# Half of the plain rows moved from ScalarE to GpSimd, and the expert weights centred in two parts

## The chip, the core and the metric

The kernel runs on one core of a Trainium2 chip. The metric is the time of one execution in microseconds of device time, the median of three runs. A core has five engines that are used here: TensorE (PE in the rows; its weight loads stand as PEld), VectorE (DVE), ScalarE (ACT), GpSimd (POOL), and SyncE (SP), which issues DMAs. Each engine works through its own list of instructions in the order in which they were written, and engines wait for each other through semaphores. Nothing is reordered at run time: an instruction that waits holds up all that stands behind it on its engine.

## What is computed

The input is 32 sequences of 250 x 64. Five stages follow, each with a residual (`h = h + stage(layernorm(h))` after the first), on 32 x 235 tokens of width 128:

```
h = tok(x)                              # three patch convolutions, averaged, plus positions
h = h + ssm(layernorm(h))               # diagonal state space, a scan in time
h = h + ffn(layernorm(h))               # one of 16 experts for each sequence
h = h + attn(layernorm(h))              # gated linear attention: s = a*s + k v^T
# the last stage, a switch layer over tokens, on x = layernorm(h):
logits = x @ switch_w.T + switch_b
probs  = softmax(logits); route_probs = max(probs); routes = argmax(probs)
pos    = running count of the token within its expert
keep   = pos < capacity                 # capacity = int(1.2 * 7520 / 16) = 564
y      = buf[routes, pos] @ expert_w[routes].T + expert_b[routes]
h      = h + where(keep, y, x) * route_probs
```

The last stage is what the change is about. A token that finds no place in its expert gets `h + x * route_probs`. In the kernel that value is written for **every** token first (the *plain rows*), and the tokens that have a place are written over later.

## The kernel before

The 32 sequences form 16 units of two sequences (470 tokens, held as four tiles of 128 tokens, `NT = 4`). There are three stretches.

**The first loop** (0 to about 190 us) does the convolutions and the scan, unit by unit.

**The second loop**, `second(u)` on each engine for u = 0 to 19 (about 190 to 450 us), is a software pipeline over units. In step u the engines work on unit u (the per-sequence expert layer, then the normalisation `u3t`), unit w = u-1 (the projections q, k, a, v), unit v_ = u-2 (the levels of the attention, which grow from blocks of 1 to blocks of 64), unit y = u-3 (the attention's output and the router) and unit z = u-4 (the ranks of tokens within experts, the scatter of rows to their slots in HBM, and the plain rows). The orders that the change touches are these.

- ScalarE in step u: copy `u3` (L884), copies of `h` (L892, L893), two plain rows tiles (L899, tiles 0 and 1), the sigmoid of `a` (L903), a table load (L905), `q` (L909), the router's 1/std (L871, L876 for unit y), `k` (L915), **two more plain rows tiles (L919, tiles 2 and 3)**, then the 1/std of unit u (L871, L875, L876; `rstd3`), then `u3t` (L927) which waits for VectorE's `ln_shift`, and copies for the attention, with `v` last (L953).
- VectorE in step u: levels of the attention (`products` L1252, `grow_q` L1260, `grow_k` L1266, `merge` L1277), with router steps written between them. `ln_shift` (L1381) waits for `rstd3`. The last router instruction, L1436, makes `r_gain`; `r_gain` and `r_lift` are the scale and the bias of the plain rows, and it raises the semaphore `prob_ready`. At the start of the next step L1252, L1260 and L1266 do the level of size 1, and `den` (L1321) waits for TensorE's attention output (L680).
- GpSimd, `body(u)`: `h2c` (L432; it waits for `v`), `seen` (L439; it waits for the rank matmuls), the slot numbers (L443 to L455), four indirect DMAs that scatter the rows `pay` to their slots (L461), and then four scalings for the expert layer of unit u+2 (L419 on 235 columns, L421 on 128, twice).
- SyncE stores the plain rows of a unit (`store_plain`, L340, L341) when `plain_ready` says that all four tiles are there.

**The tail** (about 450 us to the end): when the last rows have landed in their slots (semaphore `sent0`), SyncE loads the slots of one expert after another (the first 128 rows of expert 0 by a DMA of their own, the `lead`). TensorE first centres the expert weights (four matmuls of 512 columns at L768, into banks 0 to 3; ScalarE copies each to `wexp_c`, L961), then turns the rows (L804 and L807 for expert 0, L779 for the others), ScalarE copies them to `ut` (L975, L977, L966), TensorE multiplies by `wexp_c` (L810, L813, L786), VectorE finishes the rows, and GpSimd scatters them to the output by 72 indirect DMAs (L482, L489).

The wait ahead of the centring, and the one behind it, are these:

```
pe.wait_ge(s[f"sent{(U - 1) % PAYS}"], 16 * NT * len(range((U - 1) % PAYS, U, PAYS)))
for c in range(4):
    pe.matmul(bk[c], const("center"), wexp[:, 4 * c:4 * c + 4, :]...).then_inc(s["wexp_mm"], 1)
...
pe.wait_ge(s["wexp_ready"], 4)
```

## Time and profile before

| | |
|---|---|
| median of 3 runs | 574.41 us (574.29 to 576.59) |
| the profiled execution | 572.6 us, of which its span in the trace is 570.7 us |
| PE busy | 421.4 us (74%) |
| DVE busy | 401.6 us (70%) |
| ACT busy | 281.4 us (49%) |
| POOL busy | 251.9 us (44%) |

The shares are means over three stretches with different limits. In the second loop VectorE's busy share is nine tenths or more in nearly every slice and ScalarE's is eight, while GpSimd's is four to seven; from about 475 us on GpSimd is the only engine that is busy throughout.

All rows below are of this one profiled execution. Times are microseconds from the start of its span. In rows of the timeline the columns are start, duration, engine, line, operation, output and inputs, shapes and count, and in brackets how long the engine sat idle before it and what released it; a count over 1 joins neighbours of the same line.

### The profile page before, as it was taken

To read this page: it belongs to the slowest core of one execution; us is meant where nothing else is said; L and a number is where in the kernel's file an instruction comes from. 1 tells how busy PE (TensorE), PEld (TensorE's weight loads), DVE (VectorE), ACT (ScalarE), POOL (GpSimd) and SP (SyncE) were. 2 spreads that over 40 slices of the span, in tenths; PEclk is the share of its full clock that TensorE was granted. 3 is DMA by queue.
4 is the path that set the end of the run, shared out by engine and by line. 5 is a ranking of instruction groups with operands and counts; after the bars stand their busy time and mean duration, and the time that the engine had idled before them with its cause. 6 is when DMAs were issued, how large, how long until landed. Compare 5 with 4: busy or idle time off the path is not lost.

```text
span 570.7 us, 14456 instructions
## 1 busy us (share of the span) xinstructions
PE 421.4 (74%) x5258; PEld 303.5 (53%) x5258; DVE 401.6 (70%) x1567; ACT 281.4 (49%) x634; POOL 251.9 (44%) x370
## 2 busy tenths in 40 slices
PE   1899999999998679898988888889884157454200
PEld 0666665666664356666766666666654127353100
DVE  5967666577666468999999999999987419453500
ACT  1132333423323588878888888888973223111000
POOL 5001101111050222557576676674445517777773
PEclk9899999999999999989999999999996679856655
DMA  5043112121120000011111111111010155111000
GB/s 181 18 165 93 46 55 85 47 92 47 47 65 1 10 16 16 21 28 46 46 40 40 39 40 38 40 37 28 27 27 25 34 165 193 45 32 39 11 16 1
DMA packets 26870, 29.14 MB, mean 51 GB/s; under 512 B 5303, under 2 KB 21541, under 8 KB 26544
## 3 DMA queue, kind: packets, MB, share of 16 engines
q1 hardware_dynamic: 22016, 23.37, 13.4%
q0 software_dynamic: 4352, 4.47, 2.7%
q8 instruction: 42, 0.69, 0.5%
q10 hardware_dynamic: 432, 0.38, 0.2%
q14 instruction: 28, 0.23, 0.1%
HBM read 15.06 MB, written 17.69 MB: 57 GB/s over the span
## 4 chain that ended last, share of the span: by engine, by line
PE 36%; DVE 23%; ACT 16%; POOL 11%; issue 11%; DMA 2%; DVEq 0%; POOLq 0%
POOL out L482 9%; PE pair L524 4%; PE pair L624 4%; PE pair L584 3%; DVE state L1205 3%; PE pair L577 3%; ACT L905 3%; PE pair L633 3%; PE pair L596 2%; PE pair L614 2%; PE pair L588 2%; PE pair L755 2%; ACT std L854 2%; ACT rstd L857 2%; ACT plain L899 2%
## 5 line engine op out<-in xcount | busy, mean ns | idle before, releaser
L461 POOL DMA_INDIRECT slots<-pay,slot x64 | 74.8, 1168 | 23.5 <-issue 13.1
L407 POOL TENSOR_TENSOR qs<-xin 128x248 f32<-128x248 f32 x16 | 12.3, 766 | 135.4 <-DMA xin<-in_x 135.4
L482 POOL DMA_INDIRECT out<-res,u x56 | 54.9, 980 | 29.7 <-issue 15.8
L624 PEld LDWEIGHTS pair<-qs,k 128*32 128x32 f32 x2560 | 30.4, 113 | 54.7 <-DVE near L1277 52.4
L419 POOL TENSOR_SCALAR h<-h,gbias 128x235 f32<-128x235 f32 x32 | 31.1, 973 | 53.2 <-DMA wsel<-in_we 47.3
L624 PE MATMUL pair<-qs,k 128*32 128x32 f32 x2560 | 39.8, 200 | 17.0 <-DVE near L1277 16.3
L666 PE MATMUL pair<-u,wqka 128*128 128x470 f32 x96 | 49.8, 603 | 1.5 <-ACT u L884 1.5
L1260 DVE TENSOR_TENSOR qs<-qs,prod 128x256 f32<-128x256 f32 x96 | 39.1, 407 | 5.9 <-PE pair L624 3.8
L786 PE MATMUL pair<-wexp_c,ut 128*128 128x128 f32 x120 | 21.7, 337 | 26.0 <-DVE res L1447 26.0
L518 PE MATMUL pair<-xin,plain 128*128 128x236 f32 x128 | 30.2, 381 | 12.7 <-DVE plain L1056 12.7
L1266 DVE TENSOR_TENSOR k<-k,prod 128x256 f32<-128x256 f32 x96 | 39.0, 406 | 0.0
L839 ACT ACTIVATE sq<-pair 128x470 f32<-128x470 f32 x16 | 9.0, 563 | 58.3 <-PE pair L572 58.3
L786 PEld LDWEIGHTS pair<-wexp_c,ut 128*128 128x128 f32 x120 | 18.9, 240 | 29.5 <-issue 27.9
L524 PEld LDWEIGHTS pair<-qs,wconv 128*128 128x128 f32 x128 | 25.5, 199 | 13.9 <-issue 12.9
L531 PE MATMUL pair<-qs,wconv 128*128 128x234 f32 x128 | 32.6, 359 | 0.0
L518 PEld LDWEIGHTS pair<-xin,plain 128*128 128x128 f32 x128 | 24.9, 198 | 14.3 <-DVE plain L1056 12.7
L524 PE MATMUL pair<-qs,wconv 128*128 128x236 f32 x128 | 32.0, 375 | 0.0
L633 PE MATMUL pair<-qs,k 128*32 128x32 f32 (+1 forms) x384 | 18.6, 211 | 16.9 <-DVE near L1277 12.6
L531 PEld LDWEIGHTS pair<-qs,wconv 128*128 128x128 f32 x128 | 24.2, 189 | 12.6 <-issue 11.9
L1447 DVE SCALAR_TENSOR_TENSOR res<-pair,u 128x128 f32<-128x128 f32 x52 | 14.6, 343 | 22.8 <-DMA out<-res,u 21.9
L927 ACT ACTIVATE u3t<-h,ln_shift,ln_rstd 128x128 f32<-128x128 f32 x64 | 26.4, 482 | 4.9 <-DVE ln_shift L1381 4.9
L843 ACT ACTIVATE sq<-pair 128x470 f32<-128x470 f32 x16 | 9.0, 562 | 40.0 <-PE pair L584 40.0
(275 smaller groups left out, 1216.3 us busy)
## 6 DMA issues: line engine op xcount, KB each, us to landing
slots<-empty SPq DMA_DIRECT2D x12, 393.0 KB, 3.6
xin<-in_x SPq DMA_DIRECT2D x15, 248.0 KB, 2.9
u<-slots SPq DMA_DIRECT2D x13, 262.0 KB, 4.0
wsel<-in_we SPq DMA_DIRECT2D x32, 64.0 KB, 1.9
out<-plain SPq DMA_DIRECT2D x16, 128.0 KB
out<-plain SPq DMA_DIRECT2D x16, 107.0 KB
wexp<-in_wexp SPq DMA_DIRECT2D x1, 1024.0 KB, 4.9
bexp<-in_bexp SPq DMA_DIRECT2D x1, 1024.0 KB, 6.9
```

What stands on the lines that cost most here:

```text
L419: pool.tensor_scalar(own, own, gbias[:, at:at + 1], None, ALU.add)
L461: pool.indirect_dma_start(out=slots, out_offset=bass.IndirectOffsetOnAxis(ap=slot[z % PAYS][:, m:m + 1], axis=0), in_=pay[z % PAYS][:, m, ...
L482: pool.indirect_dma_start(out=out, out_offset=bass.IndirectOffsetOnAxis(ap=rows[e][:, m, P + 2:P + 3].bitcast(I32), axis=0), in_=res[e % R ...
L518: mm = pe.matmul(psD[:, 0:BU * LE].rearrange("p (b t) -> p b t", b=BU), wdiff[:, j, :], xin[par][:, :, 1, 2 * j:2 * j + LE], start=(j == 0 ...
L524: mm = pe.matmul(psA[:, 0:BU * LE].rearrange("p (b t) -> p b t", b=BU), wconv[:, 2 * j, :], sums[par][:, 0, :, 2 * j:2 * j + LE], start=(j ...
L531: mm = pe.matmul(psO[:, 0:BU * LO].rearrange("p (b t) -> p b t", b=BU), wconv[:, 2 * j + 1, :], sums[par][:, 1, :, 2 * j:2 * j + LO], star ...
L624: mm = pe.matmul(near_at(n, b)[32 * g:32 * g + 32, m * 32:m * 32 + 32], kk[:, at:at + 32], qq[:, at:at + 32], start=True, stop=True)
L633: mm = pe.matmul(far_ps[at:at + size, 0, c + size:c + 2 * size], kk[:, c:c + size], qq[:, c + size:c + 2 * size], start=True, stop=True)
L666: pe.matmul(two(bk[bank][:, 0:W]), wqka[:, i, :], u3[wp][:, :, 0:L], start=True, stop=True)\
L786: mm = pe.matmul(bk[6 + e % 2][:, m * P:(m + 1) * P], ut[e % 2][:, m, :], wexp_c[:, e, :], start=True, stop=True)
L1260: tt(qr, qr, tl.to_broadcast(shape), ALU.mult)
L1266: last = tt(kl, kl, tr.to_broadcast(shape), ALU.mult)
```

## The change

Three edits.

1. On ScalarE the two activations of L919 (plain tiles 2 and 3 of unit z) go. GpSimd computes these tiles instead, by two `tensor_scalar` instructions (multiply by `r_gain`, add `r_lift`, 128x128 each) at the head of `body(u)`, ahead of `h2c`. They wait for `prob_ready` and for the store that used the buffer before. A new semaphore, `plain_half`, says that they are done; SyncE's store and VectorE's next `r_lift` wait for it too. `plain_ready` now rises with ScalarE's first two tiles.
2. On TensorE the wait for `sent0` stands between the second and the third of the four centring matmuls, so the first two need only the end of the second loop.
3. The wait for all four copies of `wexp_c` behind them is replaced: two copies are waited for ahead of L807, four behind the wait for the first expert's result (`res_part`). The semaphore `bias_parts` is folded into `fold_dve` to make room; that wait is met at the same point.

```diff
             def store_plain(k, par):
                 need(sp, "plain_ready", u + 1)
+                need(sp, "plain_half", u + 1)
...
             def body(u, par):
+                if live(z):
+                    need(pool, "prob_ready", z + 1)
+                    if live(z, 2):
+                        dma_slot(pool, "plain_out", z, zp)
+                    for m in range(NT // 2, NT):
+                        ph = pool.tensor_scalar(plain[zp][:, m, :], pay[z % PAYS][:, m, 0:P], r0["gain"][:, m:m + 1],
+                                                r0["lift"][:, m:m + 1], ALU.mult, ALU.add)
+                    ph.then_inc(s["plain_half"], 1)
                 if live(v_):
...
-            pe.wait_ge(s[f"sent{(U - 1) % PAYS}"], 16 * NT * len(range((U - 1) % PAYS, U, PAYS)))
             for c in range(4):
+                if c == 2:
+                    pe.wait_ge(s[f"sent{(U - 1) % PAYS}"], 16 * NT * len(range((U - 1) % PAYS, U, PAYS)))
                 pe.matmul(bk[c], const("center"), wexp[:, 4 * c:4 * c + 4, :].rearrange("p e f -> p (e f)"),
                           start=True, stop=True).then_inc(s["wexp_mm"], 1)
...
-            pe.wait_ge(s["wexp_ready"], 4)
...
             pe.wait_ge(s["rows_in0"], 16)
+            pe.wait_ge(s["wexp_ready"], 2)
...
                     pe.wait_ge(s["res_part"], 1)
+                    pe.wait_ge(s["wexp_ready"], 4)
...
                     for m in range(NT // 2):
-                        act.activation(plain[zp][:, m, :], pay[z % PAYS][:, m, 0:P], ACT.Identity,
+                        pl = act.activation(plain[zp][:, m, :], pay[z % PAYS][:, m, 0:P], ACT.Identity,
                                             scale=r0["gain"][:, m:m + 1], bias=r0["lift"][:, m:m + 1])
+                    pl.then_inc(s["plain_ready"], 1)
...
-                if live(z):
-                    for m in range(NT // 2, NT):
-                        pl = act.activation(plain[zp][:, m, :], pay[z % PAYS][:, m, 0:P], ACT.Identity,
-                                            scale=r0["gain"][:, m:m + 1], bias=r0["lift"][:, m:m + 1])
-                    pl.then_inc(s["plain_ready"], 1)
...
                     need(dve, "plain_ready", y)
+                    need(dve, "plain_half", y)
```

ScalarE in the middle of a step of the second loop, before (`plain` are the plain rows, `ln_rstd` the 1/std; the semaphores waited for are in brackets):

```order
L909 ACTIVATE q<-pair,cols 128x2x235 [waits q_mm]
L871 ACTIVATE ln_log<-ln_agg,eps 128x4 [waits agg4]
L876 ACTIVATE ln_rstd<-ln_log 128x4 [waits log4]
L915 ACTIVATE k<-pair,cols 128x2x235 [waits k_mm]
L919 ACTIVATE plain<-pay,r_lift,r_gain 128x128 x2
L871 ACTIVATE ln_log<-ln_agg,eps 128x4 [waits agg3]
L875 ACTIVATE std<-ln_log 128x4 [waits h2c_ready,log3]
L876 ACTIVATE ln_rstd<-ln_log 128x4
```

And now, with the new kernel's line numbers:

```order
L922 ACTIVATE q<-pair,cols 128x2x235 [waits q_mm]
L883 ACTIVATE ln_log<-ln_agg,eps 128x4 [waits agg4]
L888 ACTIVATE ln_rstd<-ln_log 128x4 [waits log4]
L928 ACTIVATE k<-pair,cols 128x2x235 [waits k_mm]
L883 ACTIVATE ln_log<-ln_agg,eps 128x4 [waits agg3]
L887 ACTIVATE std<-ln_log 128x4 [waits h2c_ready,log3]
L888 ACTIVATE ln_rstd<-ln_log 128x4
```

The two plain tiles between `k` and the statistics of unit u are gone.

GpSimd where one body ends and the next begins, before:

```order
L419 TENSOR_SCALAR h<-h,gbias 128x235
L421 TENSOR_SCALAR wsel<-wsel,gate_sc 128x128
L432 TENSOR_TENSOR h2c<-v,std 128x64 [waits r_dve,rstd3,v_ready]
L439 TENSOR_TENSOR seen<-seen,onehot 128x64 [waits seen_ready,ranks]
L443 TENSOR_SCALAR pay<-cst 128x4 [waits h3]
L447 TENSOR_SCALAR r_over<-r_rank 128x4 [waits base_ready,rank_ready]
```

And now:

```order
L420 TENSOR_SCALAR h<-h,gbias 128x235
L422 TENSOR_SCALAR wsel<-wsel,gate_sc 128x128
L434 TENSOR_SCALAR plain<-pay,r_gain,r_lift 128x128 [waits plain_out1,prob_ready]
L434 TENSOR_SCALAR plain<-pay,r_gain,r_lift 128x128
L442 TENSOR_TENSOR h2c<-v,std 128x64 [waits r_dve,rstd3,v_ready]
L449 TENSOR_TENSOR seen<-seen,onehot 128x64 [waits seen_ready,ranks]
L453 TENSOR_SCALAR pay<-cst 128x4 [waits h3]
L457 TENSOR_SCALAR r_over<-r_rank 128x4 [waits base_ready,rank_ready]
```

Two plain tiles, with their waits, stand in front of `h2c`, `seen` and the slot numbers.

TensorE at the start of the tail, before (`u` are the rows loaded from the slots):

```order
L736 MATMUL pair<-seen,ones_bf 128x64 x4
L768 MATMUL pair<-wexp,cst 128x512 [waits ranked,grown,sent0,v_ready,a_ready]
L768 MATMUL pair<-wexp,cst 128x512 x3
L804 MATMUL pair<-cst,u 128x128 [waits wexp_ready,h2_ready,lead,u3_ready,h3]
L807 MATMUL pair<-cst,u 128x128 [waits rows_in0]
L807 MATMUL pair<-cst,u 128x128 x2
L810 MATMUL pair<-wexp_c,ut 128x128 [waits lead]
```

And now:

```order
L746 MATMUL pair<-seen,ones_bf 128x64 x4
L779 MATMUL pair<-wexp,cst 128x512 [waits grown,ranked,v_ready,a_ready]
L779 MATMUL pair<-wexp,cst 128x512
L779 MATMUL pair<-wexp,cst 128x512 [waits sent0]
L779 MATMUL pair<-wexp,cst 128x512
L814 MATMUL pair<-cst,u 128x128 [waits h2_ready,lead,u3_ready,h3]
L818 MATMUL pair<-cst,u 128x128 [waits wexp_ready,rows_in0]
L818 MATMUL pair<-cst,u 128x128 x2
L821 MATMUL pair<-wexp_c,ut 128x128 [waits lead]
```

The instructions stand in the same order; two waits have moved.

## Rows read from the trace of the kernel before

**Rows 1.** Chain that ended last, 342 to 374 us: start, duration, piece

```profile
349.20 0.48 ACT plain L919
...
350.23 0.42 DVE ln_shift L1381
```

**Rows 2.** Waits of DVE, 236 to 425 us: total us, times, longest

```profile
DVE ln_shift L1381 <- ACT ln_rstd L876: 4.3, 12, 0.5
DVE den L1321 <- PE pair L680: 2.9, 11, 0.3
```

**Rows 3.** Timeline of ACT and DVE around one `ln_shift`

```profile
348.81 0.87 ACT L919 ACTIVATE plain<-pay,r_lift,r_gain 128x128 f32<-128x128 f32 x2
348.56 0.38 DVE L1286 BATCH_NORM_AGGREGATE ln_agg<-ln_stats 128x2 f32<-128x6 f32 x4
349.30 0.42 DVE L1266 TENSOR_TENSOR k<-k,prod 128x256 f32<-128x256 f32 x1
350.23 0.42 DVE L1381 SCALAR_TENSOR_TENSOR ln_shift<-ln_agg,ln_rstd 128x4 f32<-128x4 f32 x1 [0.51 <-ACT ln_rstd L876]
```

**Rows 4.** Line L421: count, min/median/max ns, first and last start

```profile
L421 POOL TENSOR_SCALAR wsel<-wsel,gate_sc x32: 597/607/1142, 163.9 to 382.5; 128x128 f32<-128x128 f32 x32
```

**Rows 5.** Timeline of POOL and DVE, GpSimd's scalings beside VectorE's router steps

```profile
350.12 0.93 POOL L419 TENSOR_SCALAR h<-h,gbias 128x235 f32<-128x235 f32 x1
351.61 0.93 POOL L419 TENSOR_SCALAR h<-h,gbias 128x235 f32<-128x235 f32 x1
351.79 0.77 DVE L1260 TENSOR_TENSOR qs<-qs,prod 128x256 f32<-128x256 f32 x1
...
353.24 0.68 DVE L1420 TENSOR_TENSOR qs<-q,a 128x512 f32<-128x512 f32 x1
```

**Rows 6.** Timeline of DVE, the same router steps with GpSimd idle

```profile
394.47 0.16 DVE L1381 SCALAR_TENSOR_TENSOR ln_shift<-ln_agg,ln_rstd 128x4 f32<-128x4 f32 x1 [0.35 <-ACT ln_rstd L876]
396.62 0.68 DVE L1420 TENSOR_TENSOR qs<-q,a 128x512 f32<-128x512 f32 x1
```

**Rows 7.** Timeline of DVE and POOL where one step ends and the next begins

```profile
354.86 0.16 DVE L1436 TENSOR_SCALAR r_gain<-pay 128x4 f32<-128x4 f32 x1
355.26 0.41 DVE L1252 TENSOR_TENSOR prod<-a 128x256 f32<-128x256 f32 x1
...
356.52 0.29 POOL L432 TENSOR_TENSOR h2c<-v,std 128x64 f32<-128x64 f32 x1 [3.11 <-ACT v L953]
356.95 0.16 DVE L1321 TENSOR_SCALAR den<-pair 128x4 f32<-128x4 f32 x1 [0.26 <-PE pair L680]
```

**Rows 8.** Timeline of the start of the tail, all engines

```profile
450.15 0.30 POOL L439 TENSOR_TENSOR seen<-seen,onehot 128x64 bf16<-128x64 bf16 x1 [2.64 <-PE pair L736]
450.19 0.28 DVE L1436 TENSOR_SCALAR r_gain<-pay 128x4 f32<-128x4 f32 x1
461.39 5.15 PE L768 MATMUL pair<-wexp,cst 128*128 128x512 f32 x8 [11.34 <-DMA slots<-pay,slot]
461.82 0.34 SPq L367 DMA_DIRECT2D u<-slots  x1
464.86 0.58 ACT L961 COPY wexp_c<-pair 128x512 f32<-128x512 f32 x1 [0.81 <-PE pair L768]
467.42 0.30 PE L804 MATMUL pair<-cst,u 128*128 128x128 f32 x1 [0.87 <-ACT wexp_c L961]
467.75 0.27 ACT L975 COPY ut<-pair 128x128 f32<-128x128 f32 x1 [0.59 <-PE pair L804]
471.64 0.97 POOL L482 DMA_INDIRECT out<-res,u  x1 [1.06 <-DVE res L1485]
```

**Rows 9.** DMA issues, 440 to 480 us: KB each, median us from issue to landing

```profile
u<-slots SPq DMA_DIRECT2D x1, 65.5 KB, 1.8
```

**Rows 10.** Stretches: length, each engine's busy us, PEclk (granted clock), DMA share, GB/s

```profile
461.40:464.40 3.00, 3.00 (x4) 1.44 (x5) 0.00 (x0) 0.58 (x1) 0.00 (x0) 0.50 0.40 108
467.40:471.60 4.20, 3.58 (x26) 2.93 (x27) 2.45 (x8) 1.94 (x6) 0.97 (x1) 1.00 1.03 319
```

More of the change, by code:

```diff
@@ L222, in bass_audio_tower_kernel @@
             cen2 sq2_ready var2 std2_ready rstd2_ready u2_ready msum_ready
-            bias_parts gate_pe gate_read gate_dve gate_act pick_ready wsel0 wsel1
+            plain_half gate_pe gate_read gate_dve gate_act pick_ready wsel0 wsel1
             wsel_scaled h2T h2_ready stats3 agg3 log3 rstd3 u3_normed u3T u3_ready
@@ L706, in second @@
                     need(pe, "q_ready", w + 1)
-                    need(pe, "bias_parts", 1)
+                    need(pe, "fold_dve", 4)
                     for half in (1, 0):
@@ L1125, in bias_parts @@
                 then(dve.tensor_copy(lo, bvr[64:65, 1, :]))
-                dve.tensor_copy(bvp[:, 1, :], bvp[:, 0, :]).then_inc(s["bias_parts"], 1)
+                dve.tensor_copy(bvp[:, 1, :], bvp[:, 0, :]).then_inc(s["fold_dve"], 1)
             def gate_read(half, piece):
```

## The prediction

> **What bounds the kernel now.** I read the chain of waits first. In the second loop it runs through ScalarE from the copies of `h` to the 1/std of unit u, with the plain tiles of L919 in it; then it changes to VectorE's `ln_shift` [rows 1]. The list of VectorE's waits says the same from the other side: 4.3 us in 12 waits, 0.36 us each, are for ScalarE's 1/std, and 2.9 us in 11, 0.26 us each, are for TensorE's attention output (L680) ahead of `den` [rows 2]. The twelve are the steps u = 4 to 15, just those in which ScalarE does both L919 and a 1/std of unit u. VectorE waits for hardly anything else there, so a step is two chains of nearly equal length: ScalarE ahead of `ln_shift`, VectorE and TensorE behind it. In the tail the indirect DMAs of GpSimd set the pace from the second one on, at 471.64 [rows 8]; what comes ahead of that one moves the end, and what comes behind it does not.
>
> **ScalarE loses L919.** Two activations, 0.87 us together [rows 3], leave the path from `k` to `ln_shift`. VectorE can use only what it waited. In the step shown it had ended L1266 at 349.30 + 0.42 = 349.72 and started `ln_shift` at 350.23 after an idle 0.51 [rows 3]. Does something else come late then? The other input of the 1/std, VectorE's aggregate L1286, ends at 348.56 + 0.38 = 348.94, about when `k` ends (L919 started behind it at 348.81); the statistics would then finish about 0.87 us earlier than they did, and VectorE would be free only 0.51 us earlier. So VectorE's own work is next, and the gain is the wait: 0.36 us x 12 = 4.3 us at most. The other 0.5 us a step become idle time of ScalarE.
>
> **GpSimd gains two instructions a unit, 32 in all.** Their price: the nearest row is L421, the same 128x128 with one multiply by a column, 0.61 us at the median [rows 4]. The new form has a second column and an add, which no row shows; the longest L421, 1.14 us, is my upper end and 0.61 the lower, and I take 0.61, since shape and engine are the same. So 1.2 us per unit for two. Where do they lie? `prob_ready` rises with L1436, which ends at 354.86 + 0.16 = 355.02; `h2c` started at 356.52, after GpSimd had been idle for 3.11 us [rows 7]. That gap has 1.5 us left behind `prob_ready`, so GpSimd itself pays nothing at 0.61, and up to 0.8 us a step at 1.14; what waits for it behind (`seen`, the slots, the scalings for unit u+2) is used a step later or in the late part of the same step, so this is covered. If the cover were gone, ScalarE's statistics would wait for `h2c`; they stand far into the step, behind `k`. The store of the plain rows is released earlier, when ScalarE has its first two tiles; SyncE has nothing late behind it. The extra wait for `plain_half` on VectorE is long met.
>
> **What it costs VectorE.** The two new instructions run while VectorE does the level of size 1 (L1252 at 355.26, then L1260 and L1266), instructions that read two tiles of SBUF [rows 7]. Rows show what this does elsewhere. With GpSimd idle, VectorE takes 0.16 us for `ln_shift` and 396.62 - 394.47 = 2.15 us from there to L1420 [rows 6]. With four of GpSimd's scalings beside it `ln_shift` takes 0.42 us [rows 3], a later L1260 0.77 us under the scaling of 351.61 against about 0.41 for that shape, and the stretch 353.24 - 350.23 = 3.01 us [rows 3, 5]. So four scalings cost VectorE 0.86 us. By number, two would cost 0.43; by time (two of 0.61 us, against about 3.1 us for two of 0.93 and two of 0.61), 0.34. I take 0.35. The ends are 0 (VectorE always comes first, and GpSimd waits) and 1.22 (VectorE stands still for both). Of this, 0.26 us a step lies under the wait for L680 [rows 2], so 0.09 us is paid.
>
> The Trainium skill, page "SBUF — State Buffer", section "Who interferes with whom", says that a VectorE instruction with two SBUF inputs contends with a GpSimd instruction that reads SBUF, and that the one that comes second is blocked until the first has finished. By that rule both new instructions could stop VectorE for their whole length, the end of 1.22. The trace agrees only in part: `ln_shift` was held 0.26 us beside a scaling of 0.93 us [rows 3, 5], not for its whole length.
>
> Sum for the loop: 12 x (0.36 - 0.09) = 3.2 us gained, less 0.09 us in each of the three or four later steps that have plain rows but no 1/std, about 0.3: **2.9 us**.
>
> **The tail: a delay.** In the last body GpSimd's `seen` started at 450.15, when the ranks were there, while `prob_ready` comes at 450.19 + 0.28 = 450.47 [rows 8]. The two new instructions start then and end at about 450.47 + 1.22 + 0.1 = 451.79; `seen`, the slot numbers, the scatter and its landing follow unchanged, 451.79 - 450.15 = 1.6 us later. At 1.14 us an instruction it is 2.7 us.
>
> **The tail: a gain.** Before, TensorE started centring at 461.39 when the last rows had landed, worked 5.15 us on it, then waited 0.87 us for the last copy and turned the first rows at 467.42; ScalarE's copy of these started at 467.75, 6.36 us behind the landing [rows 8]. The first rows of expert 0 had been there much sooner: issued at 461.82 [rows 8], landed 1.8 us later [rows 9]. Now two matmuls and two copies are done while GpSimd scatters. Behind the landing come two: the second copy of that stretch started 464.86 - 461.39 = 3.47 us after it and took 0.58 [rows 8], then ScalarE is free for the rows, at about 4.1 us. That saves 6.36 - 4.1 = 2.27 us, so **0.6 us net** after the delay. But half of the warming-up goes too. The first 3.0 us of the centring ran at a granted clock of 0.50 (1.2 GHz), and the first experts at 1.00 (2.4 GHz) [rows 10]. Now the first rows come about 3.3 us behind the start of the two late matmuls, so some of the work ahead of the second scatter, 3.58 us of TensorE in that stretch [rows 10], may run at half the clock. Most of that is not on the path; I charge 0.3 us and bound it by 0 and 1.5. The tail then gives 0.3 us, between a gain of 0.6 and a loss of 2 (1.14 us an instruction and the slow clock).
>
> **Sum.** 2.9 + 0.3 = 3.2 us. The profiled execution, 572.6 us of which 570.7 are span, would become 569.4, with a span of 567.5; it lies 1.8 us below the median of the runs, and the same difference on 574.41 gives **571.2 us**.
>
> **The rivals.**
>
> *The wait only changes its name.* If the two instructions cost VectorE about 0.6 us (each holds it once), 0.6 - 0.26 = 0.34 us a step takes nearly all of the 0.36: the loop gives nothing, `ln_shift` no longer waits, and `den` comes late instead. With 0.3 us lost in later steps and the tail between +0.6 and -2: 573.8 to 577, middle 574.7. For it: three instructions with two SBUF inputs stand in a row just there. Against it: the 0.34 to 0.43 that four scalings bear out.
>
> *VectorE stands still for both.* Then 1.22 - 0.26 = 0.96 us a step is paid against 0.36: a loss of 0.60 x 12 + 0.96 x 3 = 10 us, 584 us. It decides from a cost of 0.62 us a step; halfway, at 0.9 us, the loss is 0.28 x 12 + 0.64 x 3 = 5.3 us, 580. This is what the page's rule gives, and what an instruction of 1.14 us would give.
>
> *More than forecast.* GpSimd's scalings come about 0.3 us later and VectorE's router steps 0.3 us earlier, so part of the 0.86 us moves behind L1420, where VectorE has the 0.26 us to spare. With the cost at 0.26 or less the loop gives 4.3 us and perhaps 1 us more, with 0.6 from the tail: 568.5 to 569.5.
>
> That ScalarE's shorter list brings nothing, because VectorE is bound by itself, is excluded by the twelve waits.
>
> **How the numbers follow.** Forecast 0.48, changed wait 0.30, stands still 0.12, more than forecast 0.10. About 0.5%, 2.9 us, is what a measurement can tell: below 571.5 is faster, above 577.3 slower. Since 571.2 lies near the line, I count 0.40 of the forecast's 0.48 as faster and 0.08 as the same, and 0.01 of the changed wait as slower: faster 0.50, same 0.37, slower 0.13. The range reaches from 568.7 (more than forecast) to 576.5 (nearly all of the changed wait), and leaves out the standstill.
>
> **What would show it.** Right: `ln_shift` no longer waits for ScalarE; L1252 and L1260 at the head of a step are longer, by some 0.35 us together; `den` waits less for L680; the two new instructions take 0.6 to 0.9 us each and `h2c` starts within 0.4 us of `v`; steps shorter by a quarter of a microsecond; the last rows land 1.6 us later against the last `prob_ready`, and the first rows of expert 0 are copied about 4.1 us behind it. Wrong: new instructions of over 1 us, a head of the step (L1436 to `den`) that grows by more than 0.4 us, or a clock of 0.50 through the first two experts.

## The result

The changed kernel takes 565.43 us (median; 564.37 to 566.9), the kernel before 575.5 us beside it (574.29 to 576.79): a ratio of 0.984, with a 95% interval of 0.981 to 0.988 (the two medians alone would give 0.9825). The profiled execution took 564.37 us, 562.5 of them span. It is faster, as forecast, but by about three times the forecast amount: 569.4 us was predicted for the profiled execution, which went 5.0 us below that. For the median the forecast was 571.2 us, in a range from 568.7 to 576.5, and the measured median lies 3.3 us below that range.

The page of after, its first lines, the shares of the chain of waits, and the group of the new instructions (line, engine, operation, tiles, count | busy us, mean ns | idle us ahead):

```profile
span 562.5 us, 14487 instructions
...
PE 421.7 (75%) x5258; PEld 303.5 (54%) x5258; DVE 402.6 (72%) x1567; ACT 270.6 (48%) x602; POOL 273.0 (49%) x402
...
DVE 32%; PE 25%; POOL 18%; issue 15%; ACT 5%; DMA 2%; SPq 0%; POOLq 0%; DVEq 0%
...
L434 POOL TENSOR_SCALAR plain<-pay,r_gain,r_lift 128x128 f32<-128x128 f32 x32 | 20.8, 653 | 28.2 <-DVE r_gain L1445 28.2
```

ScalarE holds 5% of the chain (16% before). To see where the time went I cut the span of each kernel at the starts of the same instructions: `ln_shift` of unit 0, the last `r_gain`, the first and the last scatter of the last unit's slots, SyncE's first load of expert rows, and the second output scatter. Distances in us (the stretch between the two slot scatters is 3.94 to 3.97 in all of them; the kernels behind the first two are those of the experiments further down):

| kernel | loop: `ln_shift` 0 to last `r_gain` | to first slot scatter | last slot scatter to row load | row load to second output scatter | span |
|---|---|---|---|---|---|
| before | 255.67 | 2.33 | 5.35 | 9.83 | 570.7 |
| after | 249.65 | 3.55 | 2.16 | 8.10 | 562.5 |
| GpSimd part alone | 251.69 | 3.55 | 2.15 | 11.35 | 565.8 |
| centring part alone | 256.06 | 2.34 | 5.31 | 8.07 | 568.9 |
| ScalarE does all four early | 257.10 | 2.33 | 3.88 | 11.27 | 572.9 |
| before, store split | 255.46 | 2.33 | 2.10 | 11.67 | 570.3 |
| after, store split | 250.97 | 3.56 | 2.11 | 8.22 | 562.3 |
| after, ScalarE padded | 255.26 | 3.55 | 2.17 | 8.23 | 567.1 |
| after, GpSimd's tiles doubled | 253.40 | 4.28 | 2.18 | 8.26 | 565.5 |
| after, tiles behind `h2c` | 246.38 | 3.55 | 2.13 | 8.06 | 558.5 |
| after, centring early | 251.89 | 3.55 | 2.12 | 8.20 | 563.1 |
| after, centring early and kept busy | 249.82 | 3.54 | 2.10 | 7.12 | 559.6 |
| both of the best | 252.47 | 3.56 | 2.12 | 7.47 | 564.9 |

Ahead of this, after reaches `ln_shift` of unit 0 1.5 us later than before (196.0 against 194.5), in code that is the same; the kernels vary between 194.0 and 196.0 there. So: 1.5 later, 6.0 from the loop, 1.2 lost to the delay of the slots, 3.2 gained ahead of the row loads, 1.7 gained in the centring, 8.2 us in all. From the second output scatter to the last one it is 89.7 to 90.1 us in all of them, as the prediction had it.

**The loop.** Waits of VectorE in after, 236 to 425 us (total us, times, longest), to be set beside [rows 2]:

```profile
DVE den L1329 <- PE pair L690: 1.6, 7, 0.3
DVE qs L1268 <- PE pair L634: 1.1, 3, 0.6
DVE near L1308 <- PE pair L634: 0.5, 1, 0.5
```

`ln_shift` is gone from the list, and `den` waits less, not more. VectorE in after around one `ln_shift` and at the head of the next step, the places of [rows 3] and [rows 7]:

```profile
347.45 0.42 DVE L1274 TENSOR_TENSOR k<-k,prod 128x256 f32<-128x256 f32 x1
347.79 0.16 DVE L1389 SCALAR_TENSOR_TENSOR ln_shift<-ln_agg,ln_rstd 128x4 f32<-128x4 f32 x1
...
350.57 0.68 DVE L1428 TENSOR_TENSOR qs<-q,a 128x512 f32<-128x512 f32 x1
...
352.24 0.16 DVE L1445 TENSOR_SCALAR r_gain<-pay 128x4 f32<-128x4 f32 x1
352.64 0.42 DVE L1260 TENSOR_TENSOR prod<-a 128x256 f32<-128x256 f32 x1
353.10 0.42 DVE L1268 TENSOR_TENSOR qs<-qs,a 128x256 f32<-128x256 f32 x1
353.43 0.42 DVE L1274 TENSOR_TENSOR k<-k,a 128x256 f32<-128x256 f32 x1
354.23 0.16 DVE L1329 TENSOR_SCALAR den<-pair 128x4 f32<-128x4 f32 x1 [0.17 <-PE pair L690]
```

Two things stand here that the prediction did not have. First, `ln_shift` starts at 347.79, while the level ahead of it ends at 347.45 + 0.42 = 347.87: 0.08 us *before* it. An instruction of VectorE that waits for nothing starts inside its predecessor (0.08 us is the median of all neighbours in before between 236 and 425 us); so a wait shown as 0.36 us was worth 0.44. Second, the three long instructions at the head of the step take 0.42 us each, as before [rows 7], with GpSimd's new pair beside them. It is not so in every step. In the step of 394.9, where the pair runs from 394.87 to 395.91, two of them take longer:

```profile
395.03 0.56 DVE L1260 TENSOR_TENSOR prod<-a 128x256 f32<-128x256 f32 x1
395.64 0.58 DVE L1268 TENSOR_TENSOR qs<-qs,a 128x256 f32<-128x256 f32 x1
```

In the steps of units 4 to 15 these 36 instructions take 16.4 us in all, against 15.3 in before: 0.09 us a step, while the waits for `den` fell by 1.3 us. The pair itself, in GpSimd's timeline of the step first shown:

```profile
352.50 1.59 POOL L434 TENSOR_SCALAR plain<-pay,r_gain,r_lift 128x128 f32<-128x128 f32 x2 [0.79 <-DVE r_gain L1445]
354.06 0.29 POOL L442 TENSOR_TENSOR h2c<-v,std 128x64 f32<-128x64 f32 x1
```

It is 1.59 us for two here. All 32 of that line (min/median/max ns):

```profile
L434 POOL TENSOR_SCALAR plain<-pay,r_gain,r_lift x32: 432/704/978, 236.0 to 446.4; 128x128 f32<-128x128 f32 x32
```

The shortest is 432 ns, and the last two, which run when VectorE is done, take 0.88 us together (the row of 445.93 below): so some 0.44 us is the price of one by itself, less than L421 [rows 4]. Beside VectorE's long instructions it is mostly GpSimd that is held, here although its pair starts at 352.50, ahead of L1260 at 352.64.

**The tail.** The timeline of before, SyncE's stores of plain rows and GpSimd's last scatter (the row loads follow at 461.82 [rows 8]):

```profile
448.45 0.38 SPq L340 DMA_DIRECT2D out<-plain  x1
448.87 0.33 SPq L341 DMA_DIRECT2D out<-plain  x1
452.18 0.75 SPq L340 DMA_DIRECT2D out<-plain  x1
452.98 0.36 SPq L341 DMA_DIRECT2D out<-plain  x1
...
456.46 0.97 POOL L461 DMA_INDIRECT slots<-pay,slot  x1 [0.30 <-issue]
```

And of after, from the last pair of GpSimd's tiles on:

```profile
445.93 0.88 POOL L434 TENSOR_SCALAR plain<-pay,r_gain,r_lift 128x128 f32<-128x128 f32 x2 [1.46 <-DVE r_gain L1445]
...
446.89 0.38 SPq L341 DMA_DIRECT2D out<-plain  x1
447.31 0.33 SPq L342 DMA_DIRECT2D out<-plain  x1
...
449.20 1.09 POOL L471 DMA_INDIRECT slots<-pay,slot  x1 [0.58 <-POOL slot L465]
...
453.14 0.97 POOL L471 DMA_INDIRECT slots<-pay,slot  x1 [0.30 <-issue]
455.30 0.34 SPq L368 DMA_DIRECT2D u<-slots  x1
455.33 3.78 PE L779 MATMUL pair<-wexp,cst 128*128 128x512 f32 x4 [5.71 <-DMA slots<-pay,slot]
```

In after the last store goes out 1.9 us ahead of the first scatter, and the loads follow 2.16 us behind the last one. In before two units' stores go out within 4.5 us of each other, the 107 rows of the later one at 452.98, half a microsecond behind the first scatter (452.52), and the loads come 5.36 us behind the last scatter. What the DMA engines did in before meanwhile, 456.4 to 461.7 us (queue: packets, MB, share of 16 engines):

```profile
q1 hardware_dynamic: 202, 0.10, 6.4%
```

6.4% of 16 engines is one engine, busy the whole time: 0.10 MB in 202 packets of 512 B. These are the packets of the second store of a unit, which takes the 107 rows of the second half tile (214 pieces); its semaphore had its last increment at 461.67, and that of the slot scatters only at 461.26, 4.80 us behind the issue of the last one. Between 458.6 and 461.3 us the store moved 112 packets and the scatters their last four. In after the last scatter landed 2.14 us behind its issue, at 455.28. So of the 3.2 us ahead of the row loads 2.7 are the scatter's landing, for which TensorE's centring waits too. The other 0.5 is SyncE's own wait: the kernel makes it wait for the stores' landing (`plain_out`) as well ahead of the loads, which the description of the kernel before leaves out. The Trainium skill, page "DMA: Bandwidth & Descriptors", section "Why a DMA increments its semaphore by 16 and not by 1", says that a transfer is dealt to the largest number of engines up to 16 that divides the size of the slowest dimension on both its sides: for 107, a prime, that is one. The trace agrees: one engine, some 7.2 us from issue to landing (447.31 to 454.58 in after, 448.87 to 456.06 in before), and 8.7 us for the one in before that started while the other was running (452.98 to 461.67).

Why the first of the two was late, ScalarE in before shows:

```profile
441.61 0.88 ACT L899 ACTIVATE plain<-pay,r_lift,r_gain 128x128 f32<-128x128 f32 x2
447.12 0.30 ACT L871 ACTIVATE ln_log<-ln_agg,eps 128x4 f32<-128x4 f32 x1 [4.63 <-DVE ln_agg L1286]
447.45 0.21 ACT L876 ACTIVATE ln_rstd<-ln_log 128x4 f32<-128x4 f32 x1
447.56 0.86 ACT L919 ACTIVATE plain<-pay,r_lift,r_gain 128x128 f32<-128x128 f32 x2
```

The first two tiles of unit 14 were done at 442.5, the other two stood behind the wait for the router's next `ln_agg`, 4.63 us, and so did the store.

### The profile page after: what moved, and what is told of

Same layout as the page of the kernel before. It is cut to its first block, busy times and chain, and to the rows that moved or that the text cites. A ratio compares the mean times of both kernels' runs of the same rounds, so it can differ in the third digit from the quotient of the medians.

```text
span 562.5 us, 14487 instructions
## 1 busy us (share of the span) xinstructions
PE 421.7 (75%) x5258; PEld 303.5 (54%) x5258; DVE 402.6 (72%) x1567; ACT 270.6 (48%) x602; POOL 273.0 (49%) x402
## 4 chain that ended last, share of the span: by engine, by line
DVE 32%; PE 25%; POOL 18%; issue 15%; ACT 5%; DMA 2%; SPq 0%; POOLq 0%; DVEq 0%
POOL out L492 9%; POOL slots L471 5%; PE pair L534 4%; DVE k L1274 3%; PE pair L594 3%; DVE qs L1268 3%; DVE state L1213 3%; PE pair L587 3%; PE pair L606 2%; DVE ln_stats L1289 2%; PE pair L598 2%; PE pair L634 2%; DVE pay L1343 2%; ACT std L866 2%; ACT rstd L869 2%
## 5 line engine op out<-in xcount | busy, mean ns | idle before, releaser
L528 PE MATMUL pair<-xin,plain 128*128 128x236 f32 x128 | 31.6, 395 | 12.4 <-DVE plain L1064 12.4
L851 ACT ACTIVATE sq<-pair 128x470 f32<-128x470 f32 x16 | 9.0, 562 | 61.3 <-PE pair L582 61.3
L434 POOL TENSOR_SCALAR plain<-pay,r_gain,r_lift 128x128 f32<-128x128 f32 x32 | 20.8, 653 | 28.2 <-DVE r_gain L1445 28.2
L534 PE MATMUL pair<-qs,wconv 128*128 128x236 f32 x128 | 30.6, 363 | 0.0
L624 PE MATMUL pair<-wsel,u 128*107 128x128 f32 (+1 forms) x128 | 27.4, 296 | 1.2 <-ACT h L905 1.2
```

Of the source, the lines that this page charges most:

```text
L528: mm = pe.matmul(psD[:, 0:BU * LE].rearrange("p (b t) -> p b t", b=BU), wdiff[:, j, :], xin[par][:, :, 1, 2 * j:2 * j + LE], start=(j == 0 ...
L534: mm = pe.matmul(psA[:, 0:BU * LE].rearrange("p (b t) -> p b t", b=BU), wconv[:, 2 * j, :], sums[par][:, 0, :, 2 * j:2 * j + LE], start=(j ...
L624: pe.matmul(dst, u2[:, c:c + rows_], wsel[n % 2][:, b, :], start=True, stop=False)
```

## The experiments

My theory at this point: the loop pays nothing for GpSimd's pair, it gains all of the twelve waits at 0.44 us, and the tail gains 3.2 us because the 107-row store leaves earlier. Rivals: the loop gains by something else in the new order; the 3.2 us come from the centring; GpSimd's pair costs VectorE something that a larger gain hides.

**Each part alone.** `a_only` is the changed kernel with the centring's waits back where they were:

```
-                if c == 2:
-                    pe.wait_ge(s[f"sent{(U - 1) % PAYS}"], ...)
+            pe.wait_ge(s[f"sent{(U - 1) % PAYS}"], ...)   # ahead of the loop over c
+            pe.wait_ge(s["wexp_ready"], 4)                # behind h2_ready
...
-            pe.wait_ge(s["wexp_ready"], 2)
...
-                    pe.wait_ge(s["wexp_ready"], 4)
```

> Edit 1 alone (plain tiles on GpSimd); the centring and its waits as before. If the parts are independent, as the trace of the changed kernel suggests (loop about -5.7 us, earlier release of the last plain rows about -2.7, delay of the slots +1.2, centring -2.1), this gives about 2 us more than the changed kernel: 7.5 to 8 us below the kernel before, ratio 0.986 to 0.988. If instead the earlier centring is what made the last rows land sooner, it gives less than 6 us.

`b_only` is the kernel before with the two waits of the centring moved as the change does.

> Edits 2 and 3 alone (centring in two parts); plain tiles on ScalarE as before. Independent parts: the first rows of expert 0 are copied about 4.1 us behind the landing instead of 6.4, so 2 us below the kernel before, ratio 0.996 to 0.997, with the loop unchanged. Rival (the TensorE clock takes it back): no gain, ratio within 0.999 to 1.001. Second rival (the early matmuls speed up the landing of the last rows): 4 us or more.

Measured: 568.19 us for the GpSimd part, ratio 0.989 (0.987 to 0.992); 572.29 us for the centring, 0.997 (0.994 to 1.000), hardly to be told from no change by its time alone. The GpSimd part gave 5.8 us where 7.5 to 8 were expected; what is missing is behind the row loads (11.35 us in the table). The first holds the loop and the row loads (251.69 and 2.15 us in the table), the second holds neither (256.06 and 5.31): the 3.2 us ahead of the loads belong to the GpSimd part. The centring part moves only the stretch behind the loads, from 9.83 to 8.07.

**Is it the store?** `act_together` is the kernel before with all four tiles at ScalarE's first place: no GpSimd, the store early.

```
-                    for m in range(NT // 2):
+                    for m in range(NT):
...
+                    pl.then_inc(s["plain_ready"], 1)
...                                    # and L919's loop over m in range(NT // 2, NT) goes
```

> The kernel before with ScalarE's four plain tiles in one go (at L899's place), so ScalarE does the same work and the plain rows of units 13 and 14 are released some 4 to 5 us earlier, but the loop keeps its path through ScalarE. Theory (the loop's gain is ScalarE's shorter list; the store of the unit before the last stands in the way of the last one): loop unchanged within 1 us, the last store lands some 1.5 us sooner, so 1 to 2 us below the kernel before, ratio 0.996 to 0.999. Rival (an earlier release of the stores is what speeds up the loop): 5 us or more below, ratio under 0.992.

Measured 572.87 us, 0.997 (0.994 to 1.000). The gap ahead of the loads fell to 3.88 us and the loop did not get shorter (257.10; it is 1.4 us longer in this profile); but of the gain in the gap nothing is left by the second output scatter, 11.27 us behind the loads against 9.83. `split_before` goes at the store itself: the same bytes, cut where 96 rows and 11 rows are stored separately.

```
-                sp.dma_start(dst[TILE:L], src[0:L - TILE, :, 1, :])
+                sp.dma_start(dst[TILE:TILE + 96], src[0:96, :, 1, :])
+                sp.dma_start(dst[TILE + 96:L], src[96:L - TILE, :, 1, :])
...                                    # the counts that wait for plain_out follow
```

> The kernel before with the store of the 107 rows of a tile as two, of 96 and of 11 rows, nothing else. Theory (the 107-row store goes through few DMA engines, 7.2 us from issue to landing, and the last rows and the row loads of the tail wait for it): it lands in 2 to 3 us, the row loads start at about 458.7 instead of 461.8, so 2.5 to 3.5 us below the kernel before, ratio 0.994 to 0.996. Rival (the late landing in the tail is the last rows' own): within 0.5 us, ratio 0.999 to 1.001.

SyncE and the last scatter in `split_before`:

```profile
454.02 0.43 SPq L342 DMA_DIRECT2D out<-plain  x1
...
457.36 0.97 POOL L462 DMA_INDIRECT slots<-pay,slot  x1 [0.30 <-issue]
459.46 0.35 SPq L368 DMA_DIRECT2D u<-slots  x1
```

The last store leaves a microsecond later than in before and the loads come 2.10 us behind the last scatter instead of 5.35; the scatter lands 2.09 us behind its issue. That is the whole 3.2 us, with nothing moved on any engine: shown. The time, 571.69 us, 0.996 (0.993 to 0.998), gained less than that, for the same reason as `act_together`: 11.67 us from the loads to the second output scatter. `split_after` makes the same cut in the changed kernel.

> The changed kernel, with the store of the 107 rows as two, of 96 and of 11 rows. Theory (in the changed kernel the last store has already landed when the last slots do, so it is in nobody's way any more): within 0.5 us of the changed kernel, row loads 2.1 us behind the last scatter as there; ratio to the kernel before 0.983 to 0.988. Rival (the store still shares DMA engines with the scatter and holds it up): 1 us or more below the changed kernel, row loads less than 1.9 us behind the last scatter.

Measured 564.89 us, 0.982 (0.978 to 0.986), beside 0.984 for after; the gap 2.11 against 2.16. There the store is out of the way already, and the cut is worth nothing.

**What takes it back.** The stretch behind the loads is TensorE's, at a clock that rises in the midst of it. Three stretches of `a_only` (length, busy us and instructions of PE, PEld, DVE, ACT, POOL, granted clock, DMA share, GB/s):

```profile
457.40:459.40 2.00, 2.00 (x4) 0.93 (x3) 0.00 (x0) 0.72 (x2) 0.00 (x0) 0.50 0.87 250
459.40:461.40 2.00, 2.00 (x4) 0.53 (x2) 0.00 (x0) 1.03 (x2) 0.00 (x0) 0.74 0.93 298
461.40:463.40 2.00, 1.10 (x7) 0.69 (x6) 0.00 (x0) 1.10 (x3) 0.00 (x0) 1.00 0.96 335
```

and one of before:

```profile
463.80:465.80 2.00, 2.00 (x5) 0.90 (x4) 0.00 (x0) 0.92 (x3) 0.00 (x0) 0.85 0.88 255
```

A mean of 0.74 over 2 us that begins at 0.50 and ends at 1.00 (1.2 and 2.4 GHz) puts the rise 5.1 us behind the load (455.36) in `a_only`; 0.85 puts it 2.6 us behind in before (461.82). In both TensorE had been idle ahead of the centring and then worked without a gap. So the four centring matmuls (eight instructions in the rows) run longer at the lower clock: 6.13 us in `a_only` (455.48 to 461.61) against 5.15 in before [rows 8]. That is 1.0 of the 1.5 us in the table; the other 0.5 is where the table counts from, since in before the centring began 0.43 us ahead of the row loads and in `a_only` 0.12 us behind them. `split_before` shows the same (0.50 until 463.5, 0.58 in the next 2 us; 6.45 us of centring). Why the rise comes at other distances from the start of the work, no run here tells. What it means is that a gain ahead of the centring reached the end only in part, unless centring did not stand there: after, with half of it done, has 8.10.

**Is it ScalarE's list?** `act_pad` is the changed kernel with two activations of the same shape back at the old place of L919, into a tile that nobody reads.

```
+                if live(z):
+                    for m in range(2):
+                        act.activation(sq2[:, m * P:(m + 1) * P], pay[z % PAYS][:, 2 + m, 0:P], ACT.Identity, ...)
```

> The changed kernel, with two activations of the same shape left at L919's place on ScalarE; they write to a scratch tile that nothing reads. GpSimd still makes the plain rows. Theory (the loop's gain is ScalarE's shorter list alone): VectorE waits for ScalarE again ahead of the shift, the four stretches of steps 4 to 15 sum to about 178 us as before instead of 172.4 to 173.8, while the tail keeps its gain; 4 to 5.5 us above the changed kernel, ratio to the kernel before 0.992 to 0.996. Rival (a part of the loop's gain comes from the earlier release of buffers and stores): the loop keeps 2 us or more of its gain, ratio under 0.990.

Its waits of VectorE, 236 to 425 us:

```profile
DVE ln_shift L1393 <- ACT ln_rstd L888: 3.6, 9, 0.5
DVE den L1333 <- PE pair L690: 1.9, 8, 0.3
```

Measured 569.67 us, 0.992 (0.990 to 0.995); the loop is back at 255.26 us, all of the gain gone, with GpSimd's pair still there. So the gain is the two activations on the way to `ln_shift`, and GpSimd's pair adds nothing to the loop: with it 255.26, without it 255.67 and 255.46. A small cost to VectorE could hide here under the wait that is left, 0.40 us a time; what speaks against a larger one are the rows of after above.

**What does GpSimd's work cost?** `pool_double` makes the pair four instructions, the added two into a scratch tile.

```
+                        pool.tensor_scalar(std2[:, (m - 2) * P:(m - 1) * P], pay[z % PAYS][:, m, 0:P], ..., ALU.mult, ALU.add)
+                    for m in range(NT // 2, NT):
```

> The changed kernel, with each of GpSimd's two plain tiles computed once more, first into a scratch tile that nothing reads: four instructions ahead of h2c instead of two. Theory (GpSimd is the one that waits at the head of a step, VectorE is not slowed): the head, from the last router instruction to den, stays at 2.0 to 2.3 us, the loop within 1 us, the tail's slots 0.9 us later; 1 to 2 us above the changed kernel, ratio to the kernel before 0.987 to 0.990. Rival (each instruction costs VectorE some 0.17 us, as the prediction took it from the scalings): 0.35 us a step more, 5 us in all, ratio 0.993 to 0.995.

Measured 567.51 us, 0.989 (0.985 to 0.993). The delay of the slots grew by 0.73 us (3.55 to 4.28) and the loop, expected to stay within 1 us, by 3.75 us over after, 2.6 over the mean of the five kernels with one pair (250.8, below). Five steps in a row took 14.48 to 14.50 us each, in which GpSimd had no gap but the fixed ones around its scatters, while VectorE waited 0.2 us for `den`. That is another limit than the one that the expectation weighed: GpSimd's own list, with two instructions more, is as long as a step. Its scalings moved behind the router stretch; the second of its pairs took 0.53 us an instruction at the median.

**The same work a few instructions later.** `pool_behind_h2c` puts the pair behind `h2c`; nothing else is changed.

> The changed kernel, with GpSimd's two plain tiles behind h2c and ahead of seen. They then run about 1.5 us later, beside VectorE's products, den and the rows of the attention's output instead of the level of size 1. Theory (what a GpSimd instruction costs VectorE depends on what VectorE does just then): few instructions with two SBUF inputs come there, so the loop stays within 1 us of the changed kernel's; the plain rows' store goes a little later and the slots of the last unit too; ratio to the kernel before 0.984 to 0.989. Rival (a fixed price an instruction wherever it stands, until now hidden by the wait for den): den no longer hides it, 2 us or more above the changed kernel.

Measured 560.65 us (559.9 to 562.79), 0.977 (0.973 to 0.982): the fastest of all, where I had expected no difference within 1 us. The loop is 246.38 us. GpSimd in one of its steps:

```profile
349.02 0.96 POOL L420 TENSOR_SCALAR h<-h,gbias 128x235 f32<-128x235 f32 x1
...
351.81 0.60 POOL L422 TENSOR_SCALAR wsel<-wsel,gate_sc 128x128 f32<-128x128 f32 x1
352.39 0.28 POOL L433 TENSOR_TENSOR h2c<-v,std 128x64 f32<-128x64 f32 x1
352.67 1.31 POOL L442 TENSOR_SCALAR plain<-pay,r_gain,r_lift 128x128 f32<-128x128 f32 x2
```

and VectorE:

```profile
345.32 0.16 DVE L1389 SCALAR_TENSOR_TENSOR ln_shift<-ln_agg,ln_rstd 128x4 f32<-128x4 f32 x1
347.47 0.68 DVE L1428 TENSOR_TENSOR qs<-q,a 128x512 f32<-128x512 f32 x1
```

The scalings (349.02) begin behind the router stretch, which takes 347.47 - 345.32 = 2.15 us, as in [rows 6] with GpSimd idle; in after it is 350.57 - 347.79 = 2.78 us, in before 3.01 [rows 3, 5]. From one `ln_shift` to the next it is 13.65 to 13.67 us in six of seven steps in a row, against 14.1 to 14.55 in after and 14.35 to 15.1 in before. In the steps shown that is 0.63 of the 0.79 us between after (14.45) and here (13.66); 0.26 of it is lost again right behind, where the scalings now lie (L1428 to the end of L1445: 2.09 us against 1.83). So a good part of what is left in the loop is where GpSimd's scalings lie beside VectorE's list. GpSimd has no gap in these steps, from `h2c` it goes to the pair, `seen` and the slots at once; in after it waits 0.79 us for `prob_ready` ahead of the pair. The steps of `pool_double`, 14.48 us, are 0.82 us longer than these, about two instructions of 0.43 us: there GpSimd's list sets the step. Here VectorE waits for nobody either, so the two lists are equally long, and the step can't be put down to one of them.

**Centring earlier still.** `centre_early` lets all four matmuls run ahead of the slots' landing:

```
-                if c == 2:
-                    pe.wait_ge(s[f"sent{(U - 1) % PAYS}"], ...)
...
-            pe.wait_ge(s["wexp_ready"], 2)
+            pe.wait_ge(s["wexp_ready"], 4)
...
-                    pe.wait_ge(s["wexp_ready"], 4)
```

> The changed kernel, with all four centring matmuls ahead of the landing of the last rows; the wait for the four copies stands ahead of L807. Nothing of the centring is left behind the landing, so the first rows of expert 0 are turned when they have landed, 1.8 us behind their issue: ScalarE copies them about 2.3 us behind the landing instead of 4.3. Theory (the clock costs part of it, since TensorE has been idle for 4 us or more when the first rows come): copies of ut 2 us sooner, the second scatter 0.5 to 1.5 us sooner, ratio to the kernel before 0.982 to 0.985. Rival (the clock of 0.50 through the first expert costs more than it saves): the second scatter no sooner or later than in the changed kernel.

Measured 565.1 us, 0.984 (0.980 to 0.989), no gain over after, as the rival said: the first rows are turned at once (`ut` at 458.01, 2.48 us behind the load), but TensorE works at the lower clock, in two stretches with the columns as above:

```profile
459.50:461.50 2.00, 1.86 (x9) 1.56 (x9) 0.70 (x2) 0.44 (x1) 0.60 (x1) 0.50 0.96 301
461.50:463.50 2.00, 1.89 (x9) 1.49 (x8) 1.74 (x6) 0.91 (x3) 0.37 (x1) 0.50 1.00 312
```

In after the stretches that begin 4 and 6 us behind the load have 0.95 and 1.00. `centre_warm` adds six matmuls behind the centring, into a bank that is free, so that TensorE is at work until the rows are there:

```
+            for i in range(6):
+                pe.matmul(bk[5], const("center"), wexp[:, 0:4, :].rearrange("p e f -> p (e f)"), start=True, stop=True)
```

> All four centring matmuls ahead of the landing, and behind them six more of the same shape into a bank that nothing reads, so that TensorE is busy until the first rows come. Theory (with the centring out of the way it is the clock of 0.50 that takes the gain back): the clock stands at 1.00 when the rows come, from the row loads to the second scatter 6.0 to 6.6 us instead of 8.1 to 8.2, so 1.5 to 2 us below the changed kernel; ratio to the kernel before 0.980 to 0.984. Rival (something else sets the second scatter, the rows' landing or VectorE): 8 us again and no gain.

Two stretches of it, 2 and 4 us behind the load:

```profile
455.50:457.50 2.00, 1.45 (x8) 0.70 (x6) 0.17 (x1) 0.66 (x2) 0.00 (x0) 1.00 0.91 246
457.50:459.50 2.00, 1.37 (x10) 1.13 (x10) 1.40 (x5) 0.54 (x2) 0.96 (x1) 1.00 0.92 274
```

Measured 562.93 us, 0.980 (0.975 to 0.985). The clock is 1.00 all through, and the second output scatter comes 7.12 us behind the load, 1.0 us sooner than in after; I had expected 6.0 to 6.6, so about half of the gain came. What sets the rest I did not test; the landing of the rows themselves is the likely one: `ut` starts 2.67 us behind the load, at 456.22.

**Both together.** `behind_h2c_warm` is `pool_behind_h2c` with the whole centring ahead of the landing and the six matmuls of `centre_warm`.

> Both together: GpSimd's plain tiles behind h2c, all four centring matmuls ahead of the landing with six more to keep TensorE busy. If the parts add: the loop of the kernel with the tiles behind h2c (steps 4 to 15 sum to 169 us) and 1.5 to 2 us less from the row loads to the second scatter; 14 to 17 us below the kernel before, ratio 0.971 to 0.976. If they don't add: no more than the kernel with the tiles behind h2c alone, 0.977.

Measured 562.53 us (561.1 to 566.77), 0.977 (0.973 to 0.982): no better than `pool_behind_h2c` alone. The profiled execution is the one of 566.77; the other three took 561.1 to 563.33. In it the stretch behind the loads is 7.47 us (the clock falls to 0.50 within it, from 462.7), but the loop is 252.47: six of its steps are 14.36 to 14.73 us after one of 13.78, with the scalings beside the router steps again, although every engine has the same order in the loop. So the order in the code allows the good phase between GpSimd and VectorE (the scalings behind the router steps), but does not fix it. What decides it is open.

## Why the prediction was wrong

Its direction, its mechanism in the loop and its centring held; what failed is that the stores, and with them the landing of the slots, would stay as they were. Point by point, in its own order:

- *ScalarE loses L919, 0.36 us x 12 = 4.3 at most.* The mechanism is right: twelve waits gone, and `act_pad` brings nine of them back. The price was too low: 0.44 us, since VectorE starts 0.08 us before its predecessor's end when nothing holds it. 12 x 0.44 = 5.3 us, and that is what the starts and ends ahead of the twelve `ln_shift` give (4.30 us of idle time in before, 0.97 of overlap in after). Five kernels with this loop (after, `a_only`, `split_after`, `centre_early`, `centre_warm`) have 249.65 to 251.89 us, mean 250.8; before, `centring alone` and `split_before` have mean 255.7: 4.9 us. The profile of after, with 6.0, is at the good end of these.
- *VectorE pays 0.35 us a step.* Its instructions at the head grew by 0.09 us a step, all of it under the wait for `den`, so the loop paid nothing; this term, 1.4 us of the forecast, was the larger miss in the loop. I had carried what GpSimd's scalings do to VectorE's router steps to the head of the step, where it was mostly the new pair that was held (0.44 us by itself, 0.65 at the mean). By the rule that I quoted from the Trainium skill, page "SBUF — State Buffer", section "Who interferes with whom", the one that comes second is blocked. The trace agrees that one of the two is held, but not on which by the starts that it shows: GpSimd in the step of 352.50, though it started first, both in the step of 394.87. The rival in which VectorE stands still for both took the side of it that did not come; the value from the nearest row, 0.35, was too high as well, and the lower end, 0, was nearly right.
- *GpSimd's price, 0.61 to 1.14 us.* 0.70 at the median, 0.43 at the least. The cover held: `h2c` comes right behind the pair (354.06), and in after no engine is seen waiting for `h2c`.
- *The slots' delay, 1.6 us.* 1.22 us: the last pair took 0.88 us for two, with VectorE done.
- *"SyncE has nothing late behind it", and "the scatter and its landing follow unchanged".* This is the step that failed. The late store of 107 rows held up the landing of the slots (4.80 us behind the last scatter, without it 2.1) and the row loads [rows 8: 461.82], which wait for the stores too; I read both as the slots' own time and put the earlier store at nothing. It was worth 3.2 us ahead of the row loads, which `split_before` shows by itself. Against the last `r_gain` the slots landed not 1.6 us later but 1.3 sooner (9.46 us behind its end, 10.79 in before).
- *The centring, 2.27 us less 0.3 for the clock.* By the row loads 1.73 us in the profile of after, 1.76 in that of the centring part alone. Counted as the prediction did, from the slots' landing to the first copy of the rows, it is 6.50 us in before and 4.34 in after: 2.2 us, against 2.0 forecast. Against the GpSimd part alone, whose centring had the clock rise 5.1 us behind the load, it is 3.25.

Sum: 2.9 became 6.0 (3.1 more), the store gave 3.2, the delay cost 0.4 less, the centring gave 0.2 less, and the late start of the loop, which kernels of the same code have too, took 1.5: 5.0 us more than forecast. By the mean of the five kernels the loop's part is 4.9, so 2.0 of its 3.1 us are the mis-sized terms and 1.1 the luck of this profile, which about makes up for the late start. The rival "more than forecast" named the loop's side of it (cost at 0, 4.3 us and perhaps 1 more); the range ended at its 568.7 since no case held the store. Of the two that speak of a loss, the changed wait is excluded by the list of waits, in which `den` waits less, and the standstill by the head of the step, which did not grow (end of L1436 to `den` 1.93 us in [rows 7], 1.83 in after).

The best kernel measured is `pool_behind_h2c` at 0.977; it beats the kernel before and the changed one.

## What to carry to other kernels

When work moves between engines, look at every consumer of what it produces, the stores too, and ask of a DMA that many things wait for how many engines its shape uses: a store of 107 rows on one engine was worth more here than half of the loop's gain. Price a wait by the start that an engine would have without it, which on VectorE lay inside its predecessor, and price interference at the place where the new work will stand, by who is already running there. Of two places in an in-order list that both have room, try both: 4 to 5 us lay between the pair ahead of and behind `h2c`, through the phase between two engines, which showed only when both were run, and which `behind_h2c_warm` with the same order did not keep.

## What the hardware showed

- The multiply and add by two columns on 128x128 in SBUF takes GpSimd 0.43 to 0.44 us by itself, from `pay` to `plain`; the multiply by one column in place, of the same shape, took 0.60 [rows 4].
- A store of 107 rows (two pieces of 512 B each) keeps one DMA engine busy for 5.8 us (214 pieces at 27 ns) and lands some 7.2 us after its issue; a scatter issued beside it landed 2.7 us later than without. Cut in 96 and 11 rows, it had landed 1.5 us after its last issue (455.56 in `split_before`).
- VectorE started an instruction that waits for nothing 0.08 us ahead of the end of the one before (the median of some 860 neighbours in before), so its shown idle time in front of a waiting one is 0.08 us short.
